# A sort pipelined one step further ahead, unused slots spread over spare rows, and VectorE's long 16-bit operations divided

### What is the reference?

```python
h = layernorm(x) @ weight                                  # 12500 x 256
msgs = edge_weight[:, None] * h[dst]
x = x + segment_sum(msgs, src, num_segments=12500) + b     # rows added by src
xn = layernorm(x) * gamma + beta
top_vals, top_idx = top_k(xn @ Wr + br, 2)                 # 2 of 8 experts
x = x + sum_e w_e * (gelu(xn @ W1[e] + b1[e]) @ W2[e] + b2[e])
```

### Which lines change?

Three things change. First, the order of the sort: TensorE makes the ranks of chunk j+2 while chunk j is spread, 6 groups among the tiles of its last two pieces and the others behind it; VectorE's first fold of chunk j+1 and the one-hot of chunk j+2 stand between the second and the third piece of chunk j; ScalarE's order and the places of the weight loads follow. Second, the unused slots of `runs_out` are filled with the numbers of 108 spare rows of zeros behind `h_rows` in place of row 0. Third, VectorE's long 16-bit operations are divided: the one-hot in 5 parts, the first fold in 2, each `hihot` in 3, each `lovals` in 2, with one semaphore increment after the last part.

```diff
+def parts(n, count):
+    return [slice(n * k // count, n * (k + 1) // count) for k in range(count)]
+HOT_PARTS, FOLD_PARTS, HI_PARTS, VAL_PARTS = 5, 2, 3, 2
...
-    h_rows = nc.dram_tensor("h_rows", (NT * P + 1, D), F32).ap()
+    h_rows = nc.dram_tensor("h_rows", (NT * P + 1 + SPARES, D), F32).ap()
...
+            pool.wait_ge(s_zero, 1)
+            g.iota(fill.rearrange("p (r w c) -> p r w c", w=3, c=RUN)[:, :, 0, :], [[RUN, FILLW // RW], [1, RUN]], base=NT * P + 1,
+                   channel_multiplier=0, allow_small_or_imprecise_dtypes=True).then_inc(s_spread, 1)
...
             def sort_chunks(i):                      # TensorE
                 for b in range(2):
                     j = 2 * i + b
-                    more = not (is_last(i, BODIES) and b)
-                    if more:
-                        start_chunk(j + 1)
-                        rank(0)
-                        rank(1)
-                        for g in range(9):
-                            count_rank(j + 1, g)
+                    more = not is_last(i, BODIES)
                     for k in range(PTILES):
-                        if more and k % 4 == 0 and k < 12:
-                            count_rank(j + 1, 9 + k // 4)
                         spread_tile(j, b, k)
...
+                    if more:
+                        start_chunk(j + 2)
+                        rank(0)
+                        rank(1)
+                    for part in range(2):
+                        for k in range(PTILES):
+                            if more and k % 5 == 0:
+                                count_rank(j + 2, 3 * part + k // 5)
+                            spread_tile(j, b, (2 + part) * PTILES + k)
...
+                    if more:
+                        for g in range(HEAD, GRPS - 2):
+                            count_rank(j + 2, g)
...
             def one_hot(j, to):                      # VectorE
-                cols = bins16[:, bass.ds(CHUNK * j, CHUNK)].rearrange("p (g c) -> p g c", c=GRP)\
-                    .unsqueeze(2).broadcast_to([P, GRPS, BINS, GRP])
-                v.tensor_tensor(to, numbers[:, :, :].unsqueeze(1).broadcast_to([P, GRPS, BINS, GRP]), cols,
-                                ALU.is_equal).then_inc(s_hot, 1)
+                for g in parts(GRPS, HOT_PARTS):
+                    n = g.stop - g.start
+                    cols = bins16[:, bass.ds(CHUNK * j + g.start * GRP, n * GRP)].rearrange("p (g c) -> p g c", c=GRP)\
+                        .unsqueeze(2).broadcast_to([P, n, BINS, GRP])
+                    last = v.tensor_tensor(to[:, g], numbers[:, :, :].unsqueeze(1).broadcast_to([P, n, BINS, GRP]), cols,
+                                           ALU.is_equal)
+                last.then_inc(s_hot, 1)
...
+            def half_fold(n_chunk):
+                dve.wait_ge(s_evac, GRPS * n_chunk + GRPS)
+                n = BINS // 2
+                for g in parts(GRPS, FOLD_PARTS):
+                    last = v.tensor_tensor(fold[:, g], place[:, g, 0:n, :], place[:, g, n:2 * n, :], ALU.add)
+                last.then_inc(s_half, 1)
+                dve.wait_ge(s_half, n_chunk + 1)
...
                 for s in range(PIECES):
-                    t = slice(s * PTILES, (s + 1) * PTILES)
+                    if s == 2 and more:
+                        half_fold(j + 1)
+                    if s == 2 and more_ranks:
+                        chunk_hot(j + 2)
                     if s >= 2 or not (is_first(i) and b == 0):
                         dve.wait_ge(s_moved, PIECES * j + s - 1)
-                    against(HI // 2, hihot[:, s % 2].rearrange("p k (n c) -> p k n c", c=2), steps_hi, hi2[:, t, :])
...
+                    for k in parts(PTILES, HI_PARTS):
+                        t = slice(s * PTILES + k.start, s * PTILES + k.stop)
+                        last = against(HI // 2, hihot[:, s % 2, k].rearrange("p k (n c) -> p k n c", c=2), steps_hi, hi2[:, t, :])
+                    last.then_inc(s_sort, 1)
+                    for k in parts(PTILES, VAL_PARTS):
...
+                    last.then_inc(s_sort, 1)
```

More of the change, by code:

```diff
@@ L84 @@
 NE += NE % 2
+HEAD = 6
 FILLS = 16
@@ L87 @@
 FILLW = NRUN * RW // (P * FILLS)
+assert FILLW % RW == 0
+SPARES = FILLW // RW * RUN
+assert SPARES <= P
 ECAP = (-(-NODES // EROWS) + 1) * EROWS
@@ L127 @@
 PAIRS = 4
-SORT = ("half", "quarter", "eighth", "sixth", "sum", "pos", "group", "hi", "hi2", "lo", "lo2", "lohot") \
+SORT = ("quarter", "eighth", "sixth", "sum", "pos", "group", "hi", "hi2", "lo", "lo2", "lohot") \
     + tuple(f"{n}{s}" for s in range(PIECES) for n in ("hihot", "vals"))
@@ L413, in gnn_moe @@
         s_cast, s_left = sem("s_cast"), sem("s_left")
+        s_spread, s_spare = sem("s_spread"), sem("s_spare")
         s_fill, s_zero, s_zeroed = sem("s_fill"), sem("s_zero"), sem("s_zeroed")
@@ L429, in gnn_moe @@
         s_run_past, s_run_to, s_tables = sem("s_run_past"), sem("s_run_to"), sem("s_tables")
-        s_rank, s_evac = sem("s_rank"), sem("s_evac")
+        s_rank, s_evac, s_half = sem("s_rank"), sem("s_evac"), sem("s_half")
         s_sort, s_rec, s_rec_row, s_vals2, s_moved, s_grid = (sem(n) for n in (
@@ L508, in load_nodes @@
                                  .rearrange("(k p) d -> p k d", p=P)).then_inc(s_xin, 16)
-            sp.wait_ge(s_zero, 1)
+            sp.wait_ge(s_spread, 1)
             fill_grid = runs_out.rearrange("(p t) w -> p (t w)", p=P)
@@ L513, in _ @@
                 sp.dma_start(fill_grid[:, k * FILLW:(k + 1) * FILLW], fill).then_inc(s_fill, 16)
-            sp.dma_start(h_rows[0:1, :], fill[0:1, 0:D]).then_inc(s_fill, 16)
             def node_tiles(i):
@@ L528, in _ @@
             sp.wait_ge(s_zero, 2)
+            sp.dma_start(h_rows[0:1, :], empty[0:1, 0, 0:D].bitcast(F32)).then_inc(s_spare, 16)
+            sp.dma_start(h_rows[NT * P + 1:NT * P + 1 + SPARES, :], empty[0:SPARES, 0, 0:D].bitcast(F32)).then_inc(s_spare, 16)
             sp.dma_start(expert_in[ZERO_AT:ZERO_AT + EROWS, :].rearrange("(p t) d -> p (t d)", p=P),
@@ L653, in _ @@
                    allow_small_or_imprecise_dtypes=True).then_inc(s_numbers, 1)
-            pool.wait_ge(s_fill, 16 * (FILLS + 1))
+            pool.wait_ge(s_fill, 16 * FILLS)
             def scatter_runs(i):
@@ L676, in _ @@
                 pool.wait_ge(s_hst[b], 16 * PAIRS // 2 * BODIES)
+            pool.wait_ge(s_spare, 32)
             def gather_rows(i):
@@ L828, in _ @@
             rank(1)
-            for g in range(GRPS - 2):
-                count_rank(0, g)
             for j in range(NCH):
+                if j % 2 == 1 and j // 2 < GRPS - 2:
+                    count_rank(0, j // 2)
                 pe.wait_ge(s_run_past, j + 1)
@@ L842, in _ @@
             pe.wait_ge(s_tables, 1)
+            start_chunk(1)
+            rank(0)
+            rank(1)
+            for g in range(GRPS - 2):
+                count_rank(1, g)
             def sort_chunks(i):
@@ L846, in sort_chunks @@
                     j = 2 * i + b
-                    more = not (is_last(i, BODIES) and b)
-                    if more:
-                        start_chunk(j + 1)
-                        rank(0)
-                        rank(1)
-                        for g in range(9):
-                            count_rank(j + 1, g)
+                    more = not is_last(i, BODIES)
                     for k in range(PTILES):
-                        if more and k % 4 == 0 and k < 12:
-                            count_rank(j + 1, 9 + k // 4)
                         spread_tile(j, b, k)
+                    if b:
+                        ln_h(i, 1)
+                        ln_T(i, 2)
+                    for k in range(PTILES):
+                        spread_tile(j, b, PTILES + k)
                     if b:
@@ L860, in sort_chunks @@
                         ln_T(i, 3)
-                    for k in range(PTILES):
-                        spread_tile(j, b, PTILES + k)
+                    else:
+                        ln_T(i, 0)
+                    if more:
+                        start_chunk(j + 2)
+                        rank(0)
+                        rank(1)
+                    for part in range(2):
+                        for k in range(PTILES):
+                            if more and k % 5 == 0:
+                                count_rank(j + 2, 3 * part + k // 5)
+                            spread_tile(j, b, (2 + part) * PTILES + k)
                     if b:
@@ L1105, in _, with sort_chunks @@
                 evac(0, g)
-            def sort_chunks(i):
+            for g in range(HEAD + 2):
+                evac(1, g)
+            def sort_chunks(i, split=False):
                 for b in range(2):
@@ L1110, in sort_chunks @@
                     more = not (is_last(i, BODIES) and b)
+                    more_ranks = not is_last(i, BODIES)
                     if b == 0:
@@ L1115, in sort_chunks @@
                         row_words(j - 1, 0, None if is_first(i) else i)
```

(53 more changed lines are left out.)

### What did one profiled run look like?

The page is one execution under the profiler, slowest core; times in us unless marked ns, Lnnn a source line. Parts: engine busy times, 40 slices in busy tenths (PEclk is TensorE's granted clock), DMA queues, the critical chain, the costliest instruction groups (busy, mean ns, idle before and its releaser), DMA issues.

```text
span 4172.3 us, 63951 instructions
## 1 busy us (share of the span) xinstructions
PE 3070.3 (74%) x15820; PEld 1977.2 (47%) x15821; DVE 2712.1 (65%) x6680; ACT 895.1 (21%) x1785; POOL 2854.1 (68%) x2581
## 2 busy tenths in 40 slices
PE   4876888848777777787777777767774445999994
PEld 3654566533333333333333333333333445888984
DVE  8898999955555555555555555555547775777773
ACT  2544444410000000000000000000003663444441
POOL 0576887777777777777777777777762775555553
PEclk8988999975666766656676666666655556999997
DMA  1132111103333333333333333333388334555556
GB/s 65 59 115 84 39 38 38 37 25 105 104 105 102 105 104 104 103 105 105 102 106 105 106 106 105 106 106 106 105 81 204 130 107 110 91 91 91 93 92 163
DMA packets 222063, 401.28 MB, mean 96 GB/s; under 512 B 53272, under 2 KB 154445, under 8 KB 219461
## 3 DMA queue, kind: packets, MB, share of 16 engines
q0 software_dynamic: 136320, 282.90, 29.0%
q1 hardware_dynamic: 78020, 100.02, 8.0%
q10 hardware_dynamic: 7552, 16.78, 1.2%
HBM read 303.88 MB, written 108.56 MB: 99 GB/s over the span
## 4 chain that ended last, share of the span: by engine, by line
PE 59%; issue 18%; DVE 10%; POOL 5%; DMA 2%; ACT 2%; DVEq 2%; POOLq 0%; ACTq 0%; SPq 0%
PE psum L912 36%; PE psum L956 11%; PE psum L800 4%; POOL expert_in L702 3%; DVE lohot L1581 2%; PE psum L787 2%; PE psum L822 2%; ACT place L1012 1%; PE psum L782 1%; DMA sums<-rows,node_st 1%; PE psum L788 1%; DVE acc L1590 1%; PE psum L967 1%; POOL runs_out L663 1%; DVEq L462 1%
## 5 line engine op out<-in xcount | busy, mean ns | idle before, releaser
L912 PE MATMUL psum<-rows,lohot 128*128 128x256 f32 x3456 | 1627.6, 594 | 593.0 <-DVE lohot L1581 336.0
L687 POOL DMA_INDIRECT rows<-h_rows,fold x1728 | 1673.7, 969 | 548.3 <-issue 473.3
L912 PEld LDWEIGHTS psum<-rows,lohot 128*128 128x128 f32 x3456 | 797.9, 274 | 1398.9 <-DVE lohot L1581 717.2
L1590 DVE TENSOR_TENSOR acc<-acc,psum 128x256 f32 x1728 | 728.4, 422 | 861.3 <-PE psum L912 850.1
L663 POOL DMA_INDIRECT runs_out<-rec_out,addr x420 | 612.0, 1457 | 302.5 <-issue 296.6
L1581 DVE TENSOR_SCALAR lohot<-ramp,fold 128x128 f32<-128x128 f32 x1728 | 618.0, 364 | 134.8 <-issue 127.6
L726 POOL DMA_INDIRECT sums<-rows,node_st x212 | 334.2, 1576 | 295.4 <-DVE rows L1854 213.2
L1166 ACT CAST fold<-psum 128x32 int32<-128x32 f32 x54 | 10.0, 186 | 2107.3 <-PE psum L895 2069.6
L702 POOL DMA_INDIRECT expert_in<-rows,slot_st x196 | 226.6, 1156 | 125.9 <-issue 63.0
L800 PE MATMUL psum<-lovals,rows 128*128 128x192 bf16 x3136 | 285.6, 247 | 23.1 <-DVE lovals L1512 23.1
L956 PE MATMUL psum<-acc,late 128*128 x2544 | 286.6, 273 | 6.8 <-DVE late L1839 6.8
(11 more groups left out here) (265 smaller groups left out, 2640.1 us busy)
## 6 DMA issues: line engine op xcount, KB each, us to landing
rows<-h_rows,fold POOLq DMA_INDIRECT x1728, 2.8
late<-expert_in SPq DMA_DIRECT2D x106, 260.0 KB, 3.2
sums<-acc SPq DMA_DIRECT2D x7, 1792.0 KB, 15.8
out_dram<-sums SPq DMA_DIRECT2D x4, 3125.0 KB, 27.2
acc<-in_x_dram SPq DMA_DIRECT2D x13, 896.0 KB
h_rows<-late SPq DMA_DIRECT2D x42, 256.0 KB, 2.9
acc<-in_L_ffn_W_dram ACTq DMA_DIRECT2D x16, 512.0 KB, 9.0
weight_pairs<-acc ACTq DMA_DIRECT2D x8, 1024.0 KB
```

Source lines behind the costliest of these rows:

```text
L687: pool.indirect_dma_start(out=rows[:, slot_k, :], out_offset=None, in_=h_rows[:, :], in_offset=bass.IndirectOffsetOnAxis(ap=rec_idx[:, b, ...
L912: mm(bank[k % 4][:, 0:D], pick[:, k % 4, :], rows[:, k % PER, :], start=True, stop=True).then_inc(s_sum, 1)
L1590: v.tensor_tensor(at, at, bank[k % 4][:, 0:D], ALU.add).then_inc(s_acc, 1)
```

### How long did it take before?

| | |
|---|---|
| median of 3 runs | 4171.56 us |
| profiled execution, its own time | 4174.04 us |
| span of its trace | 4172.3 us |
| TensorE busy | 3070.3 us (74%) |
| VectorE busy | 2712.1 us (65%) |
| GpSimd busy | 2854.1 us (68%) |
| ScalarE busy | 895.1 us (21%) |
| 420 scatters to `runs_out` | 612.0 us, 1457 ns each |
| 1728 gathers of `h_rows` | 1673.7 us, 969 ns each |

### What was expected?

VectorE and GpSimd were taken to share the sort's limit, with VectorE left as limit after the change. 4171.6 - 17 (sort) - 14 (drain) - 26 (gather's tail) = 4115; with a possible weight-stage gain 4110 us, range 4065 to 4145.

### What happened to the run time?

Change in run time: -0.71%.

The kernel after takes 4140.49 us (median of 4 runs, 4138.96 to 4142.94) against 4170.82 us before (4 runs). The ratio is 0.9929, with a 95% interval of 0.9911 to 0.9946: 30 us faster, half of the 62 us that were forecast.

A forecast was written before the change was run, and what follows sets the result against it.

The forecast's parts named there:

- One row costs the gather's tail 26 us: Gather's tail: unused slots all read one row, costing 0.33 us at each of about 80 wholly unused tiles, -26 us.
- GpSimd and VectorE share the limit of the sort: Sort: GpSimd issues scatters back to back, 27.3 us per chunk; VectorE is busy 143.6 of 160 us.
- The backlog shrinks from 26 scatters to 15, 14 us: Drain after the sort: GpSimd's 26 waiting scatters come near the last chunk's own 15, saving 11 x 1.25 = 14 us.
- Of 90 us of VectorE's idle time the order takes 55: Sort: earlier ranks and the moved half fold take VectorE's waits for matmuls; of about 90 us idle, 35 stay.
- 17 more instructions per chunk cost 38 us, 0.08 us each: VectorE in the sort: dividing operations adds 17 instructions per chunk over 28 chunks, 0.08 us each, 38 us.
- Parts unblock the scatters: Sort: GpSimd gets in where a long 16-bit VectorE operation ends, so parts of about 0.6 us shorten scatters' waits.
- Less blocked scatters may also lift the weight stage: Weight stage: less blocked scatters may speed it too, taking the forecast from the sum of 4115 to 4110 us.
- The net of the sort: Sort: -17 us net from idle time taken (55) against added instructions (38), and -14 us from the drain.

### Why the prediction missed

The direction was right and the size was not: 62 us were forecast and 30 us measured, and the term that failed most is the 55 us of idle time that the new order was to take from VectorE. The main cause of the measured gain is that the unused slots no longer read one row. With that alone the kernel before takes 4136.6 us in place of 4172.6 us, -36 us, of which the traces put 31 us at the gather's tail. The new order on top gives another -18 us (4119.1 us), and the divided operations take about 20 us back: the first gather starts at 909.7 us without them and at 929.5 us with them. So the two changes to the sort nearly cancel, and the sort of the kernel after ends where it did before (last scatter at 919.3 and 920.3 us). Point by point:

- "One row costs the gather's tail 26 us." Right in mechanism, and near in size partly by luck. The forecast multiplied about 80 wholly unused tiles by a slowing of issues of 0.33 us each. In the traces of the kernels before and after, the last 78 gathers take 112.8 and 97.9 us, so that this term is 15 us, 0.19 us each. Another 16.5 us lie behind the last gather, where transfers that had been issued were still to land and be added: the last add starts 22.0 us after the last gather before and 3.8 us after it now. This backlog of transfers was left out of the sum. With one other row for all unused slots in place of row 0 the kernel takes 4173.3 us, so the shared address is what costs, not the place of the row.
- "GpSimd and VectorE share the limit of the sort." Half wrong. GpSimd was nearly back to back (88 scatters of 1.45 us and 88 gaps of 0.30 us fill 154 of 160 us), but it was keeping up, not pacing: with the new order and whole operations it issues 91 scatters in 160 us in place of 88, still blocked at 1.40 us each, and ends 26.7 us behind VectorE's last record as against 27.0 us before. A busy engine need not be the limit; that the pace moved when VectorE's waits were taken, and GpSimd's operations stayed as they were, shows that it wasn't. It was close to it: the 91 scatters and their gaps fill 156 of 160 us.
- "The backlog shrinks from 26 scatters to 15, 14 us." Mis-sized by a misreading. Of the 26 instructions in the window 900 to 940 us only 16 are scatters that start in it, and one more reaches into it; the others are an iota and the first gathers. From the last record at 893.3 us to the last scatter at 920.3 us there are 27.0 us, 21 or 22 scatters at 1.28 us, so the backlog beyond the last chunk's own 15 was about 6 or 7. The parts took 7 us off the drain.
- "Of 90 us of VectorE's idle time the order takes 55." This is the step that failed most. The order did take the waits for matmuls, 52.2 us to 1.8 us over 800 us, but the wait for the grid that ScalarE copies rose from 4.6 to 42.1 us with it. Up to its last record VectorE is idle 103.7 us in the old order and 85.6 us in the new one, spare rows in both, so that the order took 18 us of idle time in place of 55; the last record comes 21 us earlier (893.8 to 872.8 us). The forecast removed waits and didn't ask where the delayed matmuls would be waited for next: ranks put among the last tiles of a chunk delay the grid that the next chunk's records need.
- "17 more instructions per chunk cost 38 us, 0.08 us each." Right in kind, somewhat too dear. The parts add 0.068 us of busy time each in the new order and 0.063 us in the old one, and 0.072 us when they were doubled. As some of that falls into time in which VectorE would have waited, its last record moves by less: 26.8 us for 476 instructions, 0.056 us each, in the new order, 15.0 us in the old one, and 54.3 us for 868 more when the parts were doubled, 0.063 us each. The Trainium skill, "VectorE: DVE Perf Modes", section "The TRN2 errata — SBUF-src ops pay a fixed extra latency per instruction", gives 58 cycles at 0.96 GHz, 60 ns, as the fixed term of its table, and about 150 cycles as the one measured on a single operation. The steps here are near the first, for instructions in a back-to-back stream.
- "Parts unblock the scatters." They do: 1.457 us mean before, 1.197 us after, 1.165 us with parts in the old order. What that was worth was 7 us of drain, less than its price. The Trainium skill, "SBUF — State Buffer", section "Who interferes with whom", says that a VectorE instruction with two SBUF inputs contends with a GpSimd instruction that reads SBUF, and calls the contention an exclusive lock. A scatter of 2.87 us that starts 1.0 us into a one-hot of 3.02 us and ends 0.9 us behind it agrees with that. With twice the parts, scatters of 7.8 to 12.9 us outlast many instructions of VectorE.
- "Less blocked scatters may also lift the weight stage." The forecast of 4110 us takes 5 us for this beyond the sum of its terms, and nothing came of it: from 250 to 480 us there are 114 instructions of GpSimd before and 114 after.

The net of the sort was forecast as -31 us (-17 and -14) and measured as -1 us; the tail as -26 and measured as -31 in the traces of the kernels before and after (15 and 16.5). The trace of the kernel with the spare rows alone is 38 us shorter than that of the kernel before, and 31 of them are the same tail (97.8 and 1012.0 us in place of 112.8 and 1028.4). The others are 2 us in the sort and about 5 us in the 1650 gathers ahead of the tail, which take 2097.1 us in place of 2101.6; why their pace differs between kernels is open.

### What carries over to other kernels?

Padding indices should name many different rows, even when they are all zero: with all 128 descriptors of a gather on one address the DMA share rose from 0.37 to over 0.9 here, and only the fill pattern and 108 spare rows had to change. Before you divide an engine's operations for a neighbour's sake, price the division on the engine that is divided: if it is the one that is 95% busy, the neighbour has to be the limit for the bargain to pay. When a wait is removed by reordering, follow the work that was moved to its next consumer; here 37 of 50 us came back one engine further on.

### What was not expected of the hardware?

Short parts can keep GpSimd out for longer than long ones. When the number of parts was doubled, the median scatter took 1.0 us, but at least 16 of them take 7.8 to 12.9 us. Timelines of GpSimd and of VectorE in that kernel:

```profile
595.34 0.97 POOL L679 DMA_INDIRECT runs_out<-rec_out,addr  x1 [0.30 <-issue]
596.62 7.85 POOL L679 DMA_INDIRECT runs_out<-rec_out,addr  x1 [0.30 <-issue]
604.77 0.97 POOL L679 DMA_INDIRECT runs_out<-rec_out,addr  x1 [0.30 <-issue]
```

```profile
595.50 2.42 DVE L1530 TENSOR_TENSOR rows<-steps_hi,hi 128x512 bf16<-128x512 f16 x7
597.85 1.75 DVE L1557 TENSOR_TENSOR lovals<-lohot,vals 128x576 bf16<-128x576 bf16 x4
599.53 2.42 DVE L1530 TENSOR_TENSOR rows<-steps_hi,hi 128x512 bf16<-128x512 f16 x7
601.88 1.75 DVE L1557 TENSOR_TENSOR lovals<-lohot,vals 128x576 bf16<-128x576 bf16 x4
603.55 2.37 DVE L1565 BATCH_NORM_STATS2 stats<-acc 128x6 f32 x7
```

The scatter of 7.85 us starts within the first of these four runs of parts (22 instructions in all) and ends at 604.5 us, 0.9 us after VectorE went on to its statistics; it ended at none of the boundaries between. The kernel after has three such scatters, the longest 11.62 us; without parts the longest of 420 is 2.87 us, and with parts in the old order 1.97 us. In the middle of the sort, 480 to 800 us, the mean of a scatter is 1138 ns with the parts of the change and 1392 ns with twice as many. Why GpSimd gets in at some boundaries and not at others wasn't tried.
